# A decoder layer with mixture of experts: a new order of SyncE's loads and stores in the last batch, and a new search of the schedule

## The chip, the cores and the metric

The kernel runs on one core of one Trainium2 chip. The metric is the device time of one execution in microseconds (us). It is one program for the whole layer; every transfer between memory and the core's own buffers is a DMA that an engine's queue asks for.

## What is computed

The input x has 4 batches of 512 tokens with 512 features; a second input, the context, has 256 features. Three sublayers are added to x in turn:

```
x = x + attn(layernorm(x))            # latent attention: x -> 128 -> 64, rope, causal, width 64, 4 x 512 tokens
x = x + mamba(ctx, z=layernorm(x))    # selective scan over 512 steps, 512 channels x 16 states, gated by silu(z)
x = x + moe(layernorm(x))             # 32 experts, top 4 of 2 groups of 4, 512 -> 256 -> 512, capacity 128 rows each
                                      # plus a shared expert 512 -> 512 -> 512 for every token
```

The experts' part, which the change is about, is in the reference:

```
buf = zeros(E, CAP, H).at[flat_e, slot].set(x_rep, mode='drop')
h = silu(einsum('ech,ehf->ecf', buf, w1)) * einsum('ech,ehf->ecf', buf, w3)
ob = einsum('ecf,efh->ech', h, w2)
out = weighted sum over each token's 4 experts of ob ;  shared = silu(x @ gate) * (x @ up) @ down
```

## The kernel before

**Two parts.** The first part goes through the four batches b = 0 to 3. A batch has a front (context projection, convolution, the inputs of the scan), the attention, 64 scan steps (4 channel tiles x 16 states), the gate that multiplies the scan's result (y_gate, then y_add), the second layernorm, the routing, and the shared expert in ffn_gate, ffn_up and ffn_down. One scan step is: ACT makes the decay (L1112), POOL the scan's input (L868, `scan_in`, three buffers), DVE scans (L1442) and multiplies by c (L1451), and PE broadcasts c (L1674) and sums the states (L1683). The second part loops over the 32 experts.

**Who does what at the end of a batch.** PE computes the logits (L1625). DVE chooses four experts for each token (`route`), PE counts the earlier tokens of each expert (`earlier`, L1635 to L1638), DVE makes the slots (`slots`, last L1416). POOL then scatters the tokens' rows into `rows_dram`, sixteen indirect DMAs a batch (L856). PE does the shared expert's gate and up (L1650) for f = 0 to 3, with weights in two buffers, so that the load of f = 2 waits for ffn_up 0 and that of f = 3 for ffn_up 1 (L718). The two halves of the down weights go into the same buffers (L725) after ffn_up 2 and 3. The down projection (L1663) is added to `base` on DVE (L1434, `ffn_add`), and SyncE stores four tiles a batch (L729).

**The expert part.** `ex_w` has 13 places for expert weights, of 1,536 KB each (L507). While the batches run, all 13 hold the first part's buffers: places 0 to 7 the scan's, 8 and 9 those of the gated part, 10 and 11 those of the shared expert, 12 those of the routing. So experts 0 to 9 can be loaded once the last y_gate is done, and 10 to 12 after the last ffn_down. SyncE loads each expert's 128 rows with their weights from `rows_dram` (L756), the first four once all scatters have landed. PE turns the rows (L1708), multiplies by gate and up (L1718), turns the result (L1735) and multiplies by down (L1745); DVE copies it out (L1470); POOL adds it to the output in memory by an indirect DMA (L883). These 32 adding DMAs go one at a time: each waits until the one before has landed (`added`), and the first waits for all sixteen stores (`stored`). From the fifth expert's rows on, SyncE asks for the rows of expert e and then for the weights of expert e + 9, once down projection e - 4 and the token numbers of e - 4 are through.

**What sets the order.** Each engine has one queue that it works through in order. `schedule()` writes the order of the whole first part for all five engines: `needs()` gives for each task what it waits for, `COST` its planned length, `LANDS` how long its transfer is in flight (a fixed time, whatever else is in flight), and `place()` puts tasks on the engines. First it ranks by `due()` and height; then it does so again with ranks by `latest_starts()`. A search repeats this `ROUNDS` times with the planned costs stretched at random (`STRETCH`), and takes the schedule in which the first rows load or the last ffn_down ends earliest. A task in `needs()` of a SyncE task is planned for; the wait in the program itself is in the function that issues it. The tasks of SyncE that are touched:

```
"store": [("ffn_add", b, i)],
"early": [("y_gate", B - 1, CH - 1)], "early_rest": [("early", B - 1, 0), ("down", B - 1, 1)],
"rows": [("scatter", B - 1, TT * TOPK - 1), ("ln2_T", B - 1, TT - 1)],
"late": [("ffn_down", B - 1, TT - 1), ("rows", B - 1, N_R - 1)],
```

`early` issues experts 0 to 5 in one task, `early_rest` 6 to 9 and `late` 10 to 12. In the program only the first expert load of `early` waits (for y_gate), `load_rows` 0 waits for the scatters, and each store for its ffn_add.

Of the kernel before, what the change touches and what calls it, by code (L numbers as in the profile page):

```python
# [24 lines left out]
B, T, D = 4, 512, 512  # L25
TT = T // P
# [3 lines left out]
CH = DI // P  # L30
# [16 lines left out]
N_W, N_R, N_X, N_O = 13, 4, 2, 4  # L47
N_EARLY, N_GATED, N_FFN = 6, 10, 12
# [40 lines left out]
            "slots": 0.6, "ffn_silu": 0.68, "ffn_h": 0.66, "ffn_add": 0.67, "lat_sum": 0.7, "scan": 1.22, "times_c": 0.67},  # L89
    "pool": {"e_rest": 1.5, "log1p": 1.35, "x_bias": 1.35, "ln0_rstd": 1.2, "c_rstd": 1.2, "x1_rstd": 1.6, "ln2_rstd": 1.8,  # L90
             "scatter": 1.35, "scan_in": 1.42},
    "sp": {"ctx": 0.5, "tile": 0.5, "shared": 0.5, "down": 0.5, "store": 0.5, "batch": 0.5, "blank": 1.0, "early": 3.0,
           "early_rest": 2.0, "rows": 0.5, "late": 1.5},
}
ENGINE = {task: engine for engine in COST for task in COST[engine]}

LANDS = {"ctx": 5.0, "tile": 2.8, "shared": 4.5, "down": 4.5, "store": 3.0, "batch": 5.5, "blank": 28.0, "scatter": 3.0,
         "early": 0.0, "early_rest": 0.0, "rows": 3.0, "late": 0.0}
HANDOFF, OWN = 0.2, 0.06

SHARES_PORT = ("conv", "u_gate", "split", "e_round", "dt", "dtu", "c_norm", "rope_add", "g_mul", "route", "slots")
# [1 line left out]
ONLY = {"ln2_mean": range(B - 1), "ln2_var": range(B - 1), "ln2_stats": (B - 1,), "ln2_aggr": (B - 1,)}  # L103
# [1 line left out]
LOOP = ("c_bcast", "state_sum", "decay", "scan", "times_c", "scan_in")  # L105
SIDE_PER_STEP, SIDE_MOST = 1.25, 2.5
GENERAL = (5, 6, 7)
JUSTIFIED, ROUNDS = 8, 6

READER = {  # L110
    "in_proj": "u_copy", "x_proj": "x_copy", "dt_proj": "dt_exp", "b_bcast": "b_copy",
# [13 lines left out]
def needs(task, b, i):  # L125
# [89 lines left out]
        "tile": [("ln0_T", b, i - 2)] if i >= 2 else [("in_proj", b, CH - 1)],  # L215
        "shared": [("ffn_up", b, i - 2)] if i >= 2 else [("ffn_down", b - 1, TT - 1)],
        "down": [("ffn_up", b, KF - 2 + i)],
        "store": [("ffn_add", b, i)],
        "batch": [("store", b - 2, TT - 1)],
        "blank": [("tile", 0, TT - 1)],  # L220
        "early": [("y_gate", B - 1, CH - 1)], "early_rest": [("early", B - 1, 0), ("down", B - 1, 1)],
        "rows": [("scatter", B - 1, TT * TOPK - 1), ("ln2_T", B - 1, TT - 1)],
        "late": [("ffn_down", B - 1, TT - 1), ("rows", B - 1, N_R - 1)],
    }[task]


def jobs():

    per_batch = dict(COUNT, ffn_gate_lo=KF, ffn_up_lo=KF, ffn_down_lo=TT, scatter=TT * TOPK, ctx=1, tile=TT, shared=KF,
                     down=2, store=TT, batch=1)  # L230
    once = {"weff": 0, "wout": 0, "weff_copy": 0, "wout_copy": 0, "lat_sum": 0, "blank": 0, "early": B - 1, "early_rest": B - 1, "late": B - 1}
    every = [(task, b, i) for task, n in per_batch.items() for b in range(B) for i in range(n)]
    every = [j for j in every if j[0] not in once and j[1] in ONLY.get(j[0], range(B))] + [(task, b, 0) for task, b in once.items()] + [("rows", B - 1, i) for i in range(N_R)]
    known = set(every)
    after = {}
    for task, b, i in every:
        wanted = [j for j in needs(task, b, i) if j[1] >= 0 and j[2] >= 0]
        for j in wanted:
            assert j in known, (task, b, i, j)
        n = per_batch.get(task, 1)  # L240
        before = (task, b, i - 1) if i else (task, b - 1, n - 1)
        if before in known:
            wanted.append(before)
        after[(task, b, i)] = wanted
    return after
# [23 lines left out]
STRETCH = {}  # L269
# [12 lines left out]
def latest_starts(after, then, ended):  # L282

    left = {j: len(n) for j, n in then.items()}
    back, free = {}, {engine: 0.0 for engine in COST}
    can, pending = {}, {engine: [] for engine in COST}

    def admit(j):
        can[j] = max([back[n] + cost(n) + lag(j, n) for n in then[j]], default=LANDS.get(j[0], 0.0))
        pending[ENGINE[j[0]]].append(j)  # L290

    for j in after:
        if left[j] == 0:
            admit(j)
    while any(pending.values()):
        best = None
        for engine, waiting in pending.items():
            if not waiting:
                continue
            starts = [(max(can[j], free[engine]), j) for j in waiting]  # L300
            first = min(s for s, _ in starts)
            start, j = min((x for x in starts if x[0] <= first + 0.05), key=lambda x: (-ended[x[1]], x[1]))
            if best is None or start < best[0]:
                best = (start, engine, j)
        start, engine, j = best
        pending[engine].remove(j)
        back[j] = start
        free[engine] = start + cost(j)
        for w in after[j]:
            left[w] -= 1  # L310
            if left[w] == 0:
                admit(w)
    return {j: -back[j] - cost(j) for j in after}


def schedule():

    after = jobs()
    then = {j: [] for j in after}
    for j, wanted in after.items():  # L320
        for w in wanted:
            then[w].append(j)
    def ended_in(trial):
        return max((trial[3][("rows", B - 1, 0)], trial[3][("ffn_down", B - 1, TT - 1)]))

    def justified(trial, passes):
        tried = [trial]
        while trial and len(tried) <= passes:
            ended = {j: e - LANDS.get(j[0], 0.0) for j, e in trial[3].items()}
            trial = place(after, then, latest_starts(after, then, ended))  # L330
            tried.append(trial)
        return [t for t in tried if t]

    found = justified(place(after, then, None), JUSTIFIED)
    draw = np.random.default_rng(1)
    for _ in range(ROUNDS):
        for task in ENGINE:
            STRETCH[task] = draw.uniform(0.85, 1.15)
        ranks = [latest_starts(after, then, {j: e - LANDS.get(j[0], 0.0) for j, e in t[3].items()})
                 for t in justified(place(after, then, None), 3)]  # L340
        STRETCH.clear()
        for rank in ranks:
            found += justified(place(after, then, rank), 2)
    return min(found, key=ended_in)
# [115 lines left out]


ORDER, BANK, BEFORE, ENDS = schedule()


def decoder_layer(nc, x, ctx_t, lat_w, comp_w, qk_w, in_w, xp_w, dtp_w, chan, gate_w, token_b,
                  shared_w, expert_w, const_f, const_b, out, rows_dram):
    stack = ExitStack()
    with stack:
# [5 lines left out]
        def done(task, b, i=0):  # L474

            return S[task], b * COUNT[task] + i + 1
# [27 lines left out]
        late = stack.enter_context(nc.sbuf_tensor("late", [P, 9 * T + T + 2 * P + 3], F32))  # L504

        def load_expert(sp, e, j):
            sp.dma_start(ex_w[:, j, :], expert_w[bass.ts(e, P), :]).then_inc(w_in[j], 16)  # L507

        with ExitStack() as first:
# [35 lines left out]
            def late_sb(*shape):  # L545
                return carve(late, "late", *shape)
# [37 lines left out]
            weff = late_sb(KD, DC)  # L584
            wout = late_sb(D)[0:DC, :]
# [77 lines left out]
            rows = late[:, 0:N_R * ROW].rearrange("p (r w) -> p r w", w=ROW)  # L663
# [13 lines left out]
            def _(sp):  # L677
# [58 lines left out]
                                 rowx[:, 0:1, :].to_broadcast([P, E, ROW])).then_inc(rows_zeroed, 16)  # L736
                    sp.dma_start(out[B * T:B * T + P, :], rowx[:, 1, 0:D]).then_inc(rows_zeroed, 16)

                def early(b, i):

                    sp.wait_ge(*done("y_gate", B - 1, CH - 1))
                    for e in range(N_EARLY):
                        load_expert(sp, e, e)

                def early_rest(b, i):
                    for e in range(N_EARLY, N_GATED):
                        load_expert(sp, e, e)

                def load_rows(b, e):

# [7 lines left out]
                def late_experts(b, i):  # L758

                    sp.wait_ge(*done("ffn_down", B - 1, TT - 1))  # L760
                    for e in range(N_GATED, N_W):
                        load_expert(sp, e, e)

                tasks = dict(rows=load_rows, late=late_experts, ctx=load_ctx, tile=load_tile, shared=load_shared, down=load_down, store=store, batch=load_batch,
                             blank=blank, early=early, early_rest=early_rest)
                for task, b, i in ORDER["sp"]:
                    tasks[task](b, i)

# [1049 lines left out]
```

## Time and profile before

| | |
|---|---|
| time, median of 3 runs | 1114.56 us (1109.82 to 1116.76) |
| the profiled execution | 1114.55 us, of which the span of the profile is 1112.8 us |
| busy: PE, DVE, ACT, POOL | 876.7, 793.1, 479.8, 553.6 us |
| granted TensorE clock, mean | 0.824 |
| moved by DMAs | 109.8 MB |
| expert weights | 32 loads of 1,536 KB |

PE is TensorE's matmuls, DVE VectorE, ACT ScalarE, POOL GpSimd, SP SyncE; a name with a q at its end (SPq) is the queue of that engine's sequencer, which issues DMAs. Times of rows count from the span's start. L12 is line 12 of the kernel. Expert weights and the first part's buffers are both called ex_w in the rows, as they are one tensor, and expert rows and some buffers of the first part are called late. An f32 matmul stands in the rows as two instructions.

### The profile page before, as it was taken

How to read it: one execution, taken by the hardware profiler on the slowest of the kernel's cores; microseconds unless marked ns; L12 is line 12 of the kernel's file. 1: busy time of each engine (PE TensorE's matmuls, PEld its weight loads, DVE VectorE, ACT ScalarE, POOL GpSimd, SP SyncE). 2: the span in 40 equal slices, each digit the busy share in tenths (PEclk: the TensorE clock that was granted, in tenths of full speed). 3: DMA queues.
4: the chain of work that ended last, by engine and by line, in shares of the span. 5: the costliest groups of instructions: out<-in, count | busy, mean ns of one | idle time of the engine just before them, and what ended most of it. 6: DMA issues, size and time to landing. Idle time of an engine off the chain costs nothing. (4 is left out here: it accounts for less than half of the span.)

```text
span 1112.8 us, 11552 instructions
## 1 busy us (share of the span) xinstructions
PE 876.7 (79%) x3258; PEld 491.7 (44%) x3258; DVE 793.1 (71%) x1425; ACT 479.8 (43%) x869; POOL 553.6 (50%) x507
## 2 busy tenths in 40 slices
PE   4676778587998887679869889978859698888991
PEld 1145433364554444555434556444524344333440
DVE  5489898999789999997999899999541122222330
ACT  2674485648654537376437664643200111111220
POOL 5485454865336898653448886367305012221222
PEclk8666688757679998666869996979879899999996
DMA  6440000000001222000001111001646998897542
GB/s 242 181 179 19 19 20 20 0 1 1 1 0 39 77 85 103 22 1 1 20 0 48 54 61 48 20 19 42 277 161 234 345 338 275 270 293 221 97 76 38
DMA packets 35711, 109.82 MB, mean 99 GB/s; under 512 B 7200, under 2 KB 7904, under 8 KB 31552
## 3 DMA queue, kind: packets, MB, share of 16 engines
q1 hardware_dynamic: 25920, 97.71, 24.2%
q0 software_dynamic: 9728, 11.37, 5.9%
q8 instruction: 27, 0.44, 0.2%
q14 instruction: 36, 0.29, 0.1%
HBM read 84.59 MB, written 38.80 MB: 111 GB/s over the span
## 5 line engine op out<-in xcount | busy, mean ns | idle before, releaser
L868 POOL TENSOR_TENSOR ex_w<-ex_w 128x512 f32<-128x512 f32 x256 | 332.9, 1316 | 221.8 <-DVE ex_w L1442 210.3
L1442 DVE TENSOR_TENSOR_SCAN ex_w<-bank,ex_w 128x512 f32<-128x512 f32 x256 | 303.0, 1207 | 3.1 <-POOL ex_w L868 1.2
L1112 ACT ACTIVATE bank<-ex_w,a_neg 128x512 f32<-128x512 f32 x256 | 175.3, 688 | 192.0 <-DVE ex_w L1442 188.3
L1683 PE MATMUL bank<-cf,ex_w 128*128 128x128 f32 x1024 | 188.4, 318 | 3.4 <-DVE ex_w L1451 3.4
L1674 PE MATMUL bank<-late,cb 96*128 96x512 bf16 x256 | 117.5, 462 | 78.2 <-DVE ex_w L1451 78.0
L1683 PEld LDWEIGHTS bank<-cf,ex_w 128*128 128x128 f32 x1024 | 154.5, 167 | 52.6 <-issue 34.2
L1451 DVE TENSOR_TENSOR ex_w<-ex_w,bank 128x512 f32<-128x512 f32 x256 | 164.6, 671 | 8.9 <-PE bank L1683 5.1
L883 POOL DMA_INDIRECT out<-base,ex_token x32 | 49.4, 1545 | 199.0 <-DVE ex_token L1483 143.3
L1650 PE MATMUL bank<-ex_w 128*128 128x512 f32 x256 | 127.2, 632 | 21.6 <-DMA ex_w<-shared_w 14.3
L1718 PE MATMUL bank<-ex_w,late 128*128 128x512 f32 x256 | 126.3, 618 | 1.5 <-ACT late L1127 1.5
L1483 DVE CAST ex_token<-late 128x1 uint32<-128x1 f32 x32 | 4.9, 152 | 130.9 <-DMA out<-base,ex_token 130.9
L856 POOL DMA_INDIRECT rows_dram<-ex_w,slot_i x64 | 64.2, 1003 | 67.7 <-DVE slot_i L1416 52.5
L1674 PEld LDWEIGHTS bank<-late,cb 96*128 96x128 bf16 x256 | 27.8, 109 | 128.0 <-DVE ex_w L1451 115.3
L1650 PEld LDWEIGHTS bank<-ex_w 128*128 128x128 f32 x256 | 48.8, 201 | 73.6 <-issue 61.6
L1718 PEld LDWEIGHTS bank<-ex_w,late 128*128 128x128 f32 x256 | 47.8, 197 | 49.9 <-issue 49.9
L1140 ACT COPY late<-bank 128x256 f32<-128x256 f32 x32 | 11.9, 373 | 119.2 <-PE bank L1735 119.2
L1663 PE MATMUL bank<-ex_w 128*128 128x512 f32 x128 | 60.4, 609 | 2.5 <-issue 1.6
L1745 PE MATMUL bank<-ex_w,late 128*128 128x512 f32 x128 | 60.3, 594 | 0.5 <-ACT late L1140 0.5
L1546 PE MATMUL bank<-cf,ex_w 128*128 128x128 f32 x232 | 42.2, 314 | 19.1 <-ACT ex_w L922 8.7
L1175 DVE SCALAR_TENSOR_TENSOR ex_w<-late,chn_w,ex_w 128x512 f32<-128x512 f32 x48 | 46.0, 958 | 6.8 <-ACT ex_w L932 6.0
L1546 PEld LDWEIGHTS bank<-cf,ex_w 128*128 128x128 f32 x232 | 30.8, 160 | 38.3 <-issue 19.5
L1524 PE MATMUL bank<-ex_w 128*128 128x512 f32 x64 | 34.0, 665 | 10.0 <-DMA cb<-const_b 6.9
(175 smaller groups left out, 1209.2 us busy)
## 6 DMA issues: line engine op xcount, KB each, us to landing
ex_w<-expert_w SPq DMA_DIRECT2D x32, 1536.0 KB, 8.5
ex_w<-shared_w SPq DMA_DIRECT2D x24, 512.0 KB, 3.9
rows_dram<-ex_w SPq DMA_DIRECT2D x1, 8448.0 KB, 25.1
late<-rows_dram SPq DMA_DIRECT2D x32, 264.0 KB, 3.2
base<-x_in SPq DMA_DIRECT2D x4, 1024.0 KB, 6.9
ex_w<-x_in SPq DMA_DIRECT2D x16, 256.0 KB, 2.7
out<-base SPq DMA_DIRECT2D x16, 256.0 KB, 3.0
ex_w<-ctx_t SPq DMA_DIRECT2D x4, 512.0 KB, 3.9
```

The source lines that it names most:

```text
L856: nc.gpsimd.indirect_dma_start(out=rows_dram, out_offset=bass.IndirectOffsetOnAxis(ap=slot_i[:, j:j + 1], axis=0), in_=rowx[:, j // TOPK, ...
L868: nc.gpsimd.tensor_tensor(scan_in[:, k % N_DBU, :], dtu[:, c, :], b_all[:, n, :], ALU.mult).then_inc(S["scan_in"], 1)
L1112: nc.scalar.activation(decay_ps[k % N_DA][:, :], dt_of(b, c), ACT.Exp, scale=a_neg[:, c, n:n + 1]).then_inc(S["decay"], 1)
L1442: V.tensor_tensor_scan(state[:, k % N_H, :], decay_ps[k % N_DA][:, :], scan_in[:, k % N_DBU, :], 0.0, ALU.mult, ALU.add).then_inc(S["scan" ...
L1451: V.tensor_tensor(state_c[:, k % N_HC, :], state[:, k % N_H, :], cb_ps[k % N_CB][:, :], ALU.mult).then_inc(S["times_c"], 1)
L1546: last = nc.tensor.transpose(ps[:, k * P:(k + 1) * P], src(k), ident)
L1650: last = MM(ps[:, :], shw[:, f % 2, which, k * P:(k + 1) * P], xT[:, k, :], start=(k == 0), stop=(k == KD - 1))
L1663: last = MM(ps[:, :], hT[:, f, t * P:(t + 1) * P], sh_down[:, f * D:(f + 1) * D], start=(f == 0), stop=(f == KF - 1))
L1674: MM(cb_ps[k % N_CB][:, :], pick[:, NS + n:NS + n + 1].to_broadcast([96, P]), bc_parts[:, b % 2, :], start=True, stop=True).then_inc(S["c_ ...
L1683: ins = MM(y_ps[:, t * P:(t + 1) * P], src[:, t * P:(t + 1) * P], ident, start=first and t == 0, stop=last and t == TT - 1, is_transpose=True)
L1718: last = MM(hid_ps[e % N_X][:, :], rowsT[:, e % N_X, k * P:(k + 1) * P], ex_w[:, e % N_W, k * F2:(k + 1) * F2], start=(k == 0), stop=(k == ...
L1745: last = MM(down_ps[e % N_X][:, :], hT_e[:, e % N_X, k * P:(k + 1) * P], ex_w[:, e % N_W, KD * F2 + k * D:KD * F2 + (k + 1) * D], start=(k ...
```

## The change

It does four things. `early` becomes ten tasks, one for each expert 0 to 9, each planned after certain shared loads (i is the expert): 0 and 1 after none, 2 to 5 after shared 1, 6 after shared 2, 7 after shared 3, 8 after down 0, 9 after down 1. In the last batch the stores are planned behind the four rows loads. The late experts are planned behind the last store. The search has 16 rounds where it had 6, stretches of 0.7 to 1.3 where they were 0.85 to 1.15, and another seed; so the order of all engines is chosen anew. All transfers keep their sizes, and no instruction is added or taken away.

```diff
-    "sp": {..., "blank": 1.0, "early": 3.0, "early_rest": 2.0, "rows": 0.5, "late": 1.5},
+    "sp": {..., "blank": 1.0, "early": 0.5, "rows": 0.5, "late": 1.5},
...
-JUSTIFIED, ROUNDS = 8, 6
+JUSTIFIED, ROUNDS = 8, 16
...
-        "store": [("ffn_add", b, i)],
+        "store": [("ffn_add", b, i)] + ([("rows", b, N_R - 1)] if b == B - 1 else []),
...
-        "early": [("y_gate", B - 1, CH - 1)], "early_rest": [("early", B - 1, 0), ("down", B - 1, 1)],
+        "early": [("y_gate", B - 1, CH - 1)] + [("shared", B - 1, 1), ("shared", B - 1, 2), ("shared", B - 1, 3), ("down", B - 1, 0), ("down", B - 1, 1)][:max(0, i - N_EARLY + 2) if i >= N_EARLY else int(i >= 2)],
...
-        "late": [("ffn_down", B - 1, TT - 1), ("rows", B - 1, N_R - 1)],
+        "late": [("ffn_down", B - 1, TT - 1), ("rows", B - 1, N_R - 1), ("store", B - 1, TT - 1)],
...
-    draw = np.random.default_rng(1)
+    draw = np.random.default_rng(2)
     for _ in range(ROUNDS):
         for task in ENGINE:
-            STRETCH[task] = draw.uniform(0.85, 1.15)
+            STRETCH[task] = draw.uniform(0.7, 1.3)
...
-                def early(b, i):
-
-                    sp.wait_ge(*done("y_gate", B - 1, CH - 1))
-                    for e in range(N_EARLY):
-                        load_expert(sp, e, e)
-
-                def early_rest(b, i):
-                    for e in range(N_EARLY, N_GATED):
-                        load_expert(sp, e, e)
+                def early(b, e):
+
+                    if e == 0:
+                        sp.wait_ge(*done("y_gate", B - 1, CH - 1))
+                    load_expert(sp, e, e)
```

## Rows read from the trace of the kernel before

**Rows 1.** The page's slices, 40 equal parts of the span.
```profile
DVE  5489898999789999997999899999541122222330
DMA  6440000000001222000001111001646998897542
```
**Rows 2.** The page's chain that ended last, by line.
```profile
DMA out<-base,ex_token 17%; PE bank L1650 2%; DMA ex_w<-shared_w 2%; POOL ex_w L868 2%; PE bank L1663 1%; DMA out<-base 1%; DMA rows_dram<-ex_w,slot_i 1%; DVE ex_w L1442 1%; POOL rows_dram L856 1%; DVE ex_w L1451 1%; PE bank L1683 1%; PE bank L1674 0%; DVE ex_token L1483 0%; POOL ex_w L815 0%; DVE ex_w L1300 0%
```
**Rows 3.** Busy time in the stretch 100 to 788 (engine, busy, instructions).
```profile
100.00:788.00 688.00, 564.04 (x2330) 342.09 (x2330) 640.77 (x1053) 376.77 (x677) 428.03 (x393) 0.80 0.09 29
```
**Rows 4.** The chain in order of time (start, us, what).
```profile
795.64 22.25 DMA ex_w<-shared_w
...
854.71 13.00 DMA rows_dram<-ex_w,slot_i
...
873.63 14.49 DMA out<-base
888.23 0.79 issue
889.02 6.54 DMA out<-base,ex_token
896.43 11.21 DMA out<-base,ex_token
...
1097.30 4.39 DMA out<-base,ex_token
...
1102.56 1.54 POOL out L883
```
**Rows 5.** Timeline of SyncE's queue, 787 to 834.
```profile
787.86 3.10 SPq L507 DMA_DIRECT2D ex_w<-expert_w  x6
...
826.61 7.63 SPq L718 DMA_DIRECT2D ex_w<-shared_w  x2
```
**Rows 6.** Time to landing, by window: 787.5:788.1, 790.6:791.9, 795.6:796.1, 826:827.
```profile
ex_w<-expert_w SPq DMA_DIRECT2D x1, 1536.0 KB, 7.6
...
ex_w<-expert_w SPq DMA_DIRECT2D x1, 1536.0 KB, 24.9
...
ex_w<-shared_w SPq DMA_DIRECT2D x2, 512.0 KB, 22.7
...
ex_w<-shared_w SPq DMA_DIRECT2D x1, 512.0 KB, 3.7
```
**Rows 7.** Timeline of PE, 798 to 871 (last: idle before, releaser).
```profile
798.52 5.24 PE L1625 MATMUL bank<-gw,ex_w 128*128 128x32 f32 x32 [0.88 <-ACT ex_w L1037]
818.03 11.98 PE L1650 MATMUL bank<-ex_w 128*128 128x512 f32 x24 [14.27 <-DMA ex_w<-shared_w]
...
848.51 13.97 PE L1663 MATMUL bank<-ex_w 128*128 128x512 f32 x32 [0.90 <-DVE ex_w L1430]
870.69 1.12 PE L1708 MATMUL bank<-cf,late 128*128 128x128 f32 x4 [8.21 <-DMA late<-rows_dram]
```
**Rows 8.** Timeline of POOL, first of the last batch's 16 scatters.
```profile
835.41 1.10 POOL L856 DMA_INDIRECT rows_dram<-ex_w,slot_i  x1 [41.91 <-DVE slot_i L1416]
```
**Rows 9.** Scatters' landing, windows 846.8:848.0, 854.46:855.66 (10th, 16th).
```profile
rows_dram<-ex_w,slot_i POOLq DMA_INDIRECT x1, 5.0
...
rows_dram<-ex_w,slot_i POOLq DMA_INDIRECT x1, 13.0
```
**Rows 10.** Timeline of DVE, the copy of expert 0's result.
```profile
885.02 0.69 DVE L1470 COPY base<-bank 128x512 f32<-128x512 f32 x1 [0.80 <-PE bank L1745]
```
**Rows 11.** The page's costliest groups, scan and product.
```profile
L1442 DVE TENSOR_TENSOR_SCAN ex_w<-bank,ex_w 128x512 f32<-128x512 f32 x256 | 303.0, 1207 | 3.1 <-POOL ex_w L868 1.2
L1451 DVE TENSOR_TENSOR ex_w<-ex_w,bank 128x512 f32<-128x512 f32 x256 | 164.6, 671 | 8.9 <-PE bank L1683 5.1
```
**Rows 12.** Timeline of POOL, 760 to 763, batch 2's scatters in the loop.
```profile
760.04 1.01 POOL L856 DMA_INDIRECT rows_dram<-ex_w,slot_i  x1 [0.17 <-issue]
761.08 1.28 POOL L868 TENSOR_TENSOR ex_w<-ex_w 128x512 f32<-128x512 f32 x1
```

More of the change, by code:

```diff
@@ L91 @@
              "scatter": 1.35, "scan_in": 1.42},
-    "sp": {"ctx": 0.5, "tile": 0.5, "shared": 0.5, "down": 0.5, "store": 0.5, "batch": 0.5, "blank": 1.0, "early": 3.0,
-           "early_rest": 2.0, "rows": 0.5, "late": 1.5},
+    "sp": {"ctx": 0.5, "tile": 0.5, "shared": 0.5, "down": 0.5, "store": 0.5, "batch": 0.5, "blank": 1.0, "early": 0.5,
+           "rows": 0.5, "late": 1.5},
 }
@@ L97 @@
 LANDS = {"ctx": 5.0, "tile": 2.8, "shared": 4.5, "down": 4.5, "store": 3.0, "batch": 5.5, "blank": 28.0, "scatter": 3.0,
-         "early": 0.0, "early_rest": 0.0, "rows": 3.0, "late": 0.0}
+         "early": 0.0, "rows": 3.0, "late": 0.0}
 HANDOFF, OWN = 0.2, 0.06
@@ L230, in jobs @@
                      down=2, store=TT, batch=1)
-    once = {"weff": 0, "wout": 0, "weff_copy": 0, "wout_copy": 0, "lat_sum": 0, "blank": 0, "early": B - 1, "early_rest": B - 1, "late": B - 1}
+    once = {"weff": 0, "wout": 0, "weff_copy": 0, "wout_copy": 0, "lat_sum": 0, "blank": 0, "late": B - 1}
     every = [(task, b, i) for task, n in per_batch.items() for b in range(B) for i in range(n)]
-    every = [j for j in every if j[0] not in once and j[1] in ONLY.get(j[0], range(B))] + [(task, b, 0) for task, b in once.items()] + [("rows", B - 1, i) for i in range(N_R)]
+    every = [j for j in every if j[0] not in once and j[1] in ONLY.get(j[0], range(B))] + [(task, b, 0) for task, b in once.items()] + [("rows", B - 1, i) for i in range(N_R)] + [("early", B - 1, i) for i in range(N_GATED)]
     known = set(every)
@@ L764, in _ @@
                 tasks = dict(rows=load_rows, late=late_experts, ctx=load_ctx, tile=load_tile, shared=load_shared, down=load_down, store=store, batch=load_batch,
-                             blank=blank, early=early, early_rest=early_rest)
+                             blank=blank, early=early)
                 for task, b, i in ORDER["sp"]:
```

## The prediction

> **What bounds the kernel now.** I read the page's slices first. DVE is full to about 780 us, the memory traffic of the weights fills the slices after it, and DVE has little left in the last quarter [rows 1]. Then the chain that ended last, by line: its largest entry by far is the DMA that adds expert rows to the output, 17% of the span, and shared weights come next among the DMAs [rows 2]. So there are two regimes. In the loop part, DVE does 640.8 us of work in the 688 us from 100 to 788 [rows 3]: it is bound by DVE, whose idle there is 47.2 us. In the expert part 32 adding DMAs follow one another, from the first at 889.02 to the last at 1102.56, 213.5 us, each waiting for the one before [rows 4].
>
> Between the two, in order of time, the chain shows what the change touches [rows 4]: 22.25 us of a shared-weight DMA from 795.64, 13.00 us of landing of the last scatter at 854.71, and 14.49 us for the last store at 873.63. The SyncE timeline says why [rows 5]. At 787.86 it asks for six experts in one go and only at 795.64 for the shared weights f = 0 and 1. The landings [rows 6]: the first expert after 7.6 us, the sixth after 24.9, the shared pair after 22.7, where the same load on an empty queue takes 3.7. On PE [rows 7] the logits begin at 798.52 and last 5.24, so end at 803.76; the gate matmuls begin at 818.03, after 14.27 us of idle. All that PE does later for the last batch stands behind this: the slot counts (they sit after the first 24 gate/up matmuls), and with them DVE's slots and POOL's sixteen scatters. After the last down projection (ends 862.48) PE idles again, 8.21 us, for the expert rows, which wait for the last scatter.
>
> **The change part by part.** The profiled execution took 1114.55 us, of which 1112.80 are span; the remaining 1.75 is kept. The median of the three runs is 1114.56, so the two agree.
>
> *1. Six experts at once become two.* By the new conditions experts 0 and 1 need only the gate of the last y, 2 to 5 also the shared load 1, 6 the load 2, 7 the load 3, 8 and 9 the two down loads. I need the rate of a full queue: from the first expert's landing (787.86 + 7.6 = 795.5) to the chain's end of the shared wait (795.64 + 22.25 = 817.9) came five experts (7.86 MB), the shared pair (1.05) and two stores (0.52), 9.4 MB in 22.4 us: 0.42 MB/us [rows 4, 6]. One expert is then 3.75 us, a shared load 1.25, a store or a row tile 0.63. New order: experts 0 and 1 landed at 799.2, the two stores 800.5, shared 0 and 1 at 801.7 and 803.0. That is before the logits end, so PE goes on at 803.8 and the 14.27 us go.
>
> *2. What is late next.* Experts 2 to 5 are issued at once behind shared 1 and keep the queue full to 818.6. Shared 2 is asked for 8.6 us after the gates begin (826.61 against 818.03) [rows 5, 7], at 812.4, and lands at 819.8. PE wants it after 32 matmuls and the counts: 11.98 + 0.35 + 3.5 us, 819.6. Stall 0.2. Shared 3, asked for at 819.4 behind expert 6, lands near 825 to 826 and is wanted at 826.8: none. Down 1 is the worst placed: asked for near 834, behind experts 7 and 8, with the scatters now in the same 16 engines. Without the scatters' bytes it lands at 835 to 836; with twelve of them (3.2 MB, 7.5 us) at 842 to 843. PE wants it at 836.4. Bounds 0 and 6.5 us; I take the middle, 3, since no row shows which queue gives way. Last down projection: 862.48 - 14.27 + 0.2 + 3 = 851.4.
>
> *3. Scatters.* They hang on the counts, so their first moves from 835.41 to 821.1 and the last issue from 854.71 to 840.4 [rows 4, 8]. Bytes asked for after 803.0: eight experts 12.6 MB, four shared 2.1, a store 0.3, sixteen scatters of 264 KB 4.3: 19.3 MB at 0.42 are 46 us, so all is landed at 849. Rows need 3.0 us from that landing to PE's first transpose (854.71 + 13.00 = 867.7 to 870.69) [rows 4, 7]: PE starts the experts at 852, behind its own 851.4; I write 852.5, which is 18.2 us earlier. Experts 6 to 9 no longer lie over the end of the scatters only: in the kernel before they came with landings that rose from 5.0 us to 13.0 [rows 9].
>
> *4. Stores behind the rows, late experts behind the stores.* The last store went out behind experts 10 to 12 and took 14.49 us; three issues are about 0.4 us each and cost nothing moved. Asked for near 853, with only rows and stores ahead, it should need about what a store on a free queue does, 0.63 us of data and some 3 us as for the shared load [rows 6], and the rows loads ahead, so about 858. It no longer decides: the first adding DMA then waits for its data. The copy of expert 0's result begins at 885.02 and lasts 0.69, 15.0 us after PE's start [rows 7, 10]; POOL needs another 0.8 [rows 4]. First add: 852.5 + 15.8 = 868.3 against 889.02, a gain of 20.7 us. So the stores' new place is worth 2.5 of it (18.2 come from PE). Experts 10 to 12 wait now for the last ffn_add; they land before 872, and are wanted some 60 us later. Queued behind SyncE's new waits are only these and the expert rows from the fifth on, which need the first down projection anyway.
>
> *5. The chain of adds.* It is 213.5 us for 31 links and none of it is touched: nineteen expert loads still accompany it, one per link. Its pace beside these loads is 7.4 us (889.02 to 896.43) against 5.3 without (1097.30 to 1102.56) [rows 4]. Bounds: if the earlier experts 10 to 12 leave the first links cleaner, one link's 2.1 us less; if they fall on the first links, three expert loads' time, 11.2 us more, the way they fell on the last store. I take 0, as the first link starts after their landing in both kernels. Sum: span 1112.8 - 20.7 = 1092.1, plus 1.75: **1094 us**.
>
> *6. The new search.* Sixteen rounds and wider stretches choose a new order on all five engines for all four batches. No row shows another order. The cost table for the loop is the same and DVE's work is the same; only its idle time can move. Bounds: all 47.2 us gone below [rows 3], or the POOL stall of the slower rival above. I take 0: DVE waits only 3.1 us before its scans over the whole run [rows 11], which leaves little to find and a sign that orders of this kind cover the loop.
>
> **A rule weighed.** The scatters beside experts 6 to 9 landed ever later, 5.0 us for the tenth and 13.0 for the sixteenth: 8.0 us over six, so one every 1.28 + 1.33 = 2.6 us (issue 1.28 apart: 835.41 to 854.71 over 15) [rows 4, 8, 9]. The Trainium skill, DMA: Bandwidth & Descriptors, section Queues, rings and completion order, says that each engine takes turns among its queues packet by packet; the trace agrees in that the scatters neither stop nor keep their pace. It speaks against the sum of part 3, which shares bytes only: by it every scatter next to a full queue pays, which is the first rival.
>
> **The rivals.** (a) *The scatters crawl.* Now all sixteen run beside expert loads, seven before. 16 x 2.6 = 41.8 us from 821.1: landed at 862.9, PE at 865.9, first add 881.7, gain 7.3, time 1107. For it: the rate just worked out [rows 9]. Against: the expert bytes are through by 849, and what remains then goes at the idle pace. It needs the queue to stay full throughout. (b) *The search finds a better loop.* A quarter of DVE's idle, 12 us, gives 1082. For it: two and a half times the rounds. Against: the 3.1 us of waits at the scans. (c) *The slower side: scatters block POOL in the loop.* POOL makes the scan's input and also issues sixteen scatters a batch, 1.28 us apart, 20.4 us. The kernel before puts scan inputs between them while the loop runs (a scan input at 761.08 after a scatter at 760.04) [rows 12]. An order that issues a batch's sixteen in one block in mid-loop starves DVE for 20.4 less three buffered inputs of 1.88 us each (1207 + 671 ns) [rows 11], 14.8 us. One block leaves a gain (1109); two, 29.6 us, give 1124, slower than before; the turn is at 20.7 us. Against: POOL's cost of a scatter is in the table and did not change. (d) *The loads do not move*, as the planner is free to place experts 2 to 5 late or the shared pair early: then the shared pair waits for two experts at most in any order the conditions allow, and the time stays between 1094 and 1100, inside the forecast's own range.
>
> **How the numbers follow.** Forecast 0.57 (its own range 1088 to 1102: 3.5 us around from down 1, a few from the order); (a) 0.13; (b) 0.17; (c) one block 0.06, two or more 0.07. A measurement of this kernel tells about 1%, 11 us. Faster by more than that, under 1103.4: the forecast, (b) and 0.02 of (a), together 0.76. Within: the rest of (a) 0.11, one block 0.06 and a lesser share of two blocks 0.02, together 0.19. Slower: 0.05. Range 1078 to 1109: (b) with a third of the idle below, (a) and one block above.
>
> **What would show it.** Right: PE's idle after the logits under 2 us, the first gates near 804; no pause of 8 us before the expert rows, the first transpose at 850 to 856; the last store landed before expert 0's copy; the first add at 866 to 872 and 213 us from there to the last. Landings of scatters above 13 us, or a gap in PE before the second half of the down projection, would be (a). The time of the last y gate, 787.86 before, shows the search by itself: every us there is one in the result. The prediction is wrong if that time moves by over 10 us, if the first add stays above 880, or if the adds take more than 220 us.

## The result and the profile after

The changed kernel took 1107.49 us in the median of 15 runs against 1114.57 for the kernel before, ratio 0.9942 with the 95% interval [0.9917, 0.9968]. It is faster, but by 7 us where 20.6 had been forecast. The time lies inside the stated range, 1078 to 1109, near its upper end; by the prediction's bound of 1% it is no change. The ratios and intervals of this text leave out slow executions, those over 1.5% above the fastest of their kernel, such as one of the changed kernel's fifteen (1115.25 us) and one of the four of half_pool_new below (1088.51 us).

The profiled execution took 1102.19 us, span 1100.4. Its steps beside those of the kernel before:

| | before | after | difference |
|---|---|---|---|
| last y_gate done, first expert asked for | 787.86 | 799.92 | +12.1 |
| from there to the first adding DMA | 101.16 | 79.72 | -21.4 |
| from the first to the last adding DMA | 213.54 | 210.60 | -2.9 |
| span | 1112.8 | 1100.4 | -12.4 |

The second line is the tail that SyncE's order was to shorten: 20.7 us were forecast for it. The first line is what took the gain away again. SyncE's queue in the changed kernel (timeline, start and length in us), which answers to [rows 5]:

```profile
799.92 0.81 SPq L507 DMA_DIRECT2D ex_w<-expert_w  x2
802.55 0.81 SPq L718 DMA_DIRECT2D ex_w<-shared_w  x2
804.06 0.94 SPq L729 DMA_DIRECT2D out<-base  x2
805.04 2.02 SPq L507 DMA_DIRECT2D ex_w<-expert_w  x4
825.86 0.33 SPq L718 DMA_DIRECT2D ex_w<-shared_w  x1
826.25 0.42 SPq L507 DMA_DIRECT2D ex_w<-expert_w  x1
...
860.67 1.75 SPq L752 DMA_DIRECT2D late<-rows_dram  x4
862.46 4.41 SPq L729 DMA_DIRECT2D out<-base  x4
866.92 1.41 SPq L507 DMA_DIRECT2D ex_w<-expert_w  x3
```

Two experts go out, then the shared pair. PE's timeline shows what it is worth (the bracket is the idle time before the group and its releaser), against [rows 7]:

```profile
812.05 3.38 PE L1646 MATMUL bank<-ex_w 128*128 128x512 f32 x4 [1.76 <-DMA ex_w<-shared_w]
815.26 4.08 PE L1621 MATMUL bank<-gw,ex_w 128*128 128x32 f32 x32
819.15 10.11 PE L1646 MATMUL bank<-ex_w 128*128 128x512 f32 x20
...
851.81 13.97 PE L1659 MATMUL bank<-ex_w 128*128 128x512 f32 x32 [0.90 <-DVE ex_w L1426]
865.62 0.60 PE L1704 MATMUL bank<-cf,late 128*128 128x128 f32 x4
```

The wait of 14.27 us is 1.76 us, and the 8.21 us before the expert rows are gone: L1704 follows the down projection without idle time. The new order also put four gate matmuls ahead of the logits. These end at 819.34, 19.4 us after the last y_gate. On POOL the first adding DMA now waits for data (its releaser is a DVE cast, which stands just behind the copy that it needs) and no longer for a store:

```profile
837.06 1.09 POOL L852 DMA_INDIRECT rows_dram<-ex_w,slot_i  x1 [31.49 <-DVE slot_i L1412]
...
856.31 0.97 POOL L852 DMA_INDIRECT rows_dram<-ex_w,slot_i  x1 [0.30 <-issue]
879.64 1.59 POOL L879 DMA_INDIRECT out<-base,ex_token  x1 [22.36 <-DVE ex_token L1479]
```

Then the loop part. Busy time up to the last y_gate, the columns those of [rows 3] (PE, PEld, DVE, ACT, POOL), first the kernel before:

```profile
0.00:787.86 787.86, 621.83 (x2507) 369.82 (x2508) 706.48 (x1133) 429.32 (x760) 486.80 (x455) 0.79 0.14 47
```

then the changed one:

```profile
0.00:799.92 799.92, 622.48 (x2519) 364.22 (x2520) 718.72 (x1134) 427.77 (x760) 486.17 (x455) 0.81 0.14 47
```

DVE does the same tasks (one record more, an ffn_add of 0.7 us that falls before the end of the stretch) and is busy 12.2 us longer; its idle time is 81.4 us in one and 81.2 in the other. So the new order doesn't make DVE wait more: its instructions got longer. Some groups shrank, more grew. Two of the three that grew most, in the kernel before (busy us, mean ns):

```profile
L1259 DVE TENSOR_SCALAR ex_w<-ex_w,mvc,rs 128x64 f32<-128x64 f32 x16 | 7.6, 536 | 0.0
L1273 DVE TENSOR_TENSOR ex_w<-ex_w 64x512 f32<-64x512 f32 x8 | 5.5, 682 | 0.1
```

and the same two after:

```profile
L1255 DVE TENSOR_SCALAR ex_w<-ex_w,mvc,rs 128x64 f32<-128x64 f32 x16 | 9.2, 634 | 0.0
L1269 DVE TENSOR_TENSOR ex_w<-ex_w 64x512 f32<-64x512 f32 x8 | 9.2, 1151 | 0.1
```

The adds of the rope take 1151 ns in the mean instead of 682 for the same 64x512 elements: 655 to 1653 ns each, where each took 673 to 689. Together the two groups make 5.3 of the 12.2 us. Groups that read a bank of the matmul's memory keep their length (ffn_h: 677 ns in one, 678 in the other).

### The profile page after: what moved, and what is told of

The parts are those of the page before. It is cut to its first block and busy times, and to the rows that moved or that the text cites. A ratio compares the mean times of both kernels' runs of the same rounds, so it can differ in the third digit from the quotient of the medians.

```text
span 1100.4 us, 11552 instructions
## 1 busy us (share of the span) xinstructions
PE 870.6 (79%) x3258; PEld 483.0 (44%) x3258; DVE 804.1 (73%) x1425; ACT 478.4 (43%) x869; POOL 553.2 (50%) x507
## 5 line engine op out<-in xcount | busy, mean ns | idle before, releaser
L1679 PE MATMUL bank<-cf,ex_w 128*128 128x128 f32 x1024 | 189.6, 319 | 4.6 <-DVE ex_w L1447 4.6
L1679 PEld LDWEIGHTS bank<-cf,ex_w 128*128 128x128 f32 x1024 | 155.3, 167 | 52.0 <-issue 28.8
L1646 PE MATMUL bank<-ex_w 128*128 128x512 f32 x256 | 131.5, 651 | 5.5 <-DVE prod L1397 2.1
L1714 PE MATMUL bank<-ex_w,late 128*128 128x512 f32 x256 | 121.4, 598 | 1.5 <-ACT late L1123 1.5
L1542 PE MATMUL bank<-cf,ex_w 128*128 128x128 f32 x232 | 47.4, 343 | 27.9 <-ACT ex_w L918 13.3
L1659 PE MATMUL bank<-ex_w 128*128 128x512 f32 x128 | 61.2, 615 | 2.0 <-DVE ex_w L1426 1.5
L1741 PE MATMUL bank<-ex_w,late 128*128 128x512 f32 x128 | 60.6, 595 | 0.5 <-ACT late L1136 0.5
L1542 PEld LDWEIGHTS bank<-cf,ex_w 128*128 128x128 f32 x232 | 35.2, 179 | 48.5 <-issue 30.8
L1520 PE MATMUL bank<-ex_w 128*128 128x512 f32 x64 | 36.1, 718 | 12.8 <-DMA cb<-const_b 7.0
```

The source lines that it names most:

```text
L1542: last = nc.tensor.transpose(ps[:, k * P:(k + 1) * P], src(k), ident)
L1646: last = MM(ps[:, :], shw[:, f % 2, which, k * P:(k + 1) * P], xT[:, k, :], start=(k == 0), stop=(k == KD - 1))
L1659: last = MM(ps[:, :], hT[:, f, t * P:(t + 1) * P], sh_down[:, f * D:(f + 1) * D], start=(f == 0), stop=(f == KF - 1))
L1679: ins = MM(y_ps[:, t * P:(t + 1) * P], src[:, t * P:(t + 1) * P], ident, start=first and t == 0, stop=last and t == TT - 1, is_transpose=True)
L1714: last = MM(hid_ps[e % N_X][:, :], rowsT[:, e % N_X, k * P:(k + 1) * P], ex_w[:, e % N_W, k * F2:(k + 1) * F2], start=(k == 0), stop=(k == ...
L1741: last = MM(down_ps[e % N_X][:, :], hT_e[:, e % N_X, k * P:(k + 1) * P], ex_w[:, e % N_W, KD * F2 + k * D:KD * F2 + (k + 1) * D], start=(k ...
```

## The experiments

**The two halves apart.** Four kernels were measured together. Three of them keep the order of PE, ACT, DVE and POOL to the task, as the search of the kernel before gives it, and only rearrange SyncE's list afterwards; the early experts are one task each, as in the change. `_behind(order, tasks, anchor)` takes the tasks out of the list and puts them right behind the anchor.

```diff
 ORDER, BANK, BEFORE, ENDS = schedule()      # needs(), search and seed as before
...
+sp = _behind(sp, [("early", L, e) for e in range(2, 6)], ("store", L - 1, TT - 1))
+for e, anchor in ((6, ("shared", L, 2)), (7, ("shared", L, 3)), (8, ("down", L, 0)), (9, ("down", L, 1))):
+    sp = _behind(sp, [("early", L, e)], anchor)
+sp = _behind(sp, [("store", L, t) for t in range(TT)] + [("late", L, 0)], ("rows", L, N_R - 1))
+ORDER["sp"] = sp
```

The whole tail on the old order:

> The order of PE, ACT, DVE and POOL is that of the kernel before, to the task; only SyncE's queue has the new places of experts, stores and late experts. Theory (the tail gains what was forecast, the search gives half of it back): last y_gate at 788 as before, first add at about 868, time 1094, ratio to before 0.981 to 0.984. Rival (the search is neutral and the shorter tail of the one profiled execution was luck, or came with the new order of PE): last y_gate at 788, first add above 876, ratio 0.990 to 0.996.

Measured: 1092.7 us, ratio 0.9806 [0.977, 0.9843]. The theory holds for the time and against its rival, whose ratio began at 0.990, and the prediction's 1094 would have been right to 1.3 us for this kernel. That closeness is partly luck. In the profiled execution the last y_gate is at 793.91, 6 us later than expected, the first add at 869.95, and from one to the other are 76.0 us, 4.4 less than forecast.

The new order with the old tail (the mirror image of the list above, applied to the changed kernel):

> The order of PE, ACT, DVE and POOL is that of the changed kernel, SyncE's queue has experts, stores and late experts of the last batch in the places of the kernel before (six experts at once ahead of the shared pair, four after the last down load, last store behind the late experts). Theory: last y_gate near 800, as in the changed kernel, then a tail as long as before (101 us to the first add): time 1125 to 1128, ratio 1.009 to 1.013. Rival (the search is neutral): last y_gate 786 to 792 and ratio 0.997 to 1.003.

Measured: 1129.13 us, ratio 1.0129 [1.0097, 1.0161], last y_gate at 800.63, DVE busy 718.45 us until then. The theory holds; the time is 1 us above the expected ones, and from the last y_gate to the first add are 105.8 us (800.63 to 906.38) where 101 were expected. The wait for the shared pair is back with the old list, as PE's timeline shows:

```profile
827.45 3.75 PE L1662 MATMUL bank<-ex_w 128*128 128x512 f32 x4 [16.45 <-DMA ex_w<-shared_w]
```

So the search costs 1129.1 - 1114.2 = 14.9 us by this pair, and 1107.5 - 1092.7 = 14.8 by the other pair (the changed kernel against the tail on the old order, measured apart, with the kernel before at 1114.6 and 1114.2 beside them); the tail gives 21.5 and 21.6. The two parts add up.

Where do the 14.8 us lie? The two profiles of the new order have the last y_gate at 799.9 and 800.6, the five of the old order at 787.9 to 797.8, in the mean 791.5: 8.7 us later, of which DVE's busy time makes 12.2 more and its idle time 3.5 less. Another 3.7 us come behind the last y_gate: with the new tail, the first add follows it after 79.7 us in the new order and after 76.0 in the old one. The four gate matmuls ahead of the logits, 3.4 us with 1.8 us of wait before them, fit that, though no run moved them alone: the logits end 19.4 us after the last y_gate instead of 15.8, the first scatter goes out after 37.1 instead of 33.6, and PE starts on the experts after 65.7 instead of 62.0. Some 2 us are in neither, which is within the scatter of single profiles.

The experts' places alone (the first three added lines):

> Order of the kernel before on the four compute engines; only the ten early experts go to their new places, stores and late experts stay. Theory: the experts carry nearly all, as the last store then lands about 869, when the first expert's result is ready too: first add 868 to 870, ratio 0.982 to 0.986. Rival (the last store behind the late experts is what counts): first add 874 or later, ratio 0.987 to 0.992.

Measured: 1090.92 us, ratio 0.9785 [0.9754, 0.9816]; the first add is at 868.97, released by the last store, which goes out behind the three late experts and takes 15.1 us to land. The first add came where the theory had it; the ratio came out lower than its 0.982 to 0.986.

The stores' and late experts' places alone (the added line with `store`, with six experts at once and four after the last down load):

> Order of the kernel before on the four compute engines and for the ten early experts; only stores and late experts go to their new places. Theory: the first add waits for its data instead of the last store, 2.5 us earlier: first add 886 to 887, ratio 0.996 to 0.999. Rival (the stores bring the whole of the 14.5 us that the chain shows): first add near 877, ratio 0.987 to 0.991.

Measured: 1117.61 us, ratio 1.0025 [0.9998, 1.0052]. From the last y_gate to the first add are 98.6 us (797.77 to 896.39), 2.5 less than before and just what was forecast, and the first add waits for its data. It comes 10 us later than expected because the last y_gate does; the last section shows why. The time shows nothing of the 2.5 us: the ratio missed the theory's 0.996 to 0.999 and is nearer to a loss. Nor does it between the whole tail and the experts alone: 76.0 us from y_gate to first add against 79.8, but medians of 1092.7 and 1090.9 with overlapping intervals. Whether the stores' move is worth its 2.5 to 4 us on average is left open; it isn't more.

**Does the gating behind the shared pair matter?** Experts 6 to 9 go out with 2 to 5:

```diff
-for e, anchor in ((6, ("shared", L, 2)), ...): sp = _behind(sp, [("early", L, e)], anchor)
+sp = _behind(sp, [("early", L, e) for e in range(6, 10)], ("early", L, 5))
```

> Order of the kernel before on the four compute engines and the new tail on SyncE, but experts 6 to 9 go out at once with 2 to 5 behind shared load 1, ahead of shared loads 2 and 3 and the down loads. Theory (a shared load waits 3.75 us for each expert queued before it): shared 2 lands about 15 us later than with the gating, PE idles 12 to 15 us ahead of gate 2, time 1102 to 1107, ratio 0.989 to 0.994. Rival (the order of the loads behind the first pair does not matter, since the expert bytes have to come in anyway before the rows): time within 4 us of 1092.7, ratio 0.977 to 0.984.

Measured: 1106.49 us, ratio 0.9937 [0.9903, 0.9972], 13.8 us above the gated version, as the theory had it and not the rival. First the gate of f = 2 on PE in the gated version, and then from its list of DMA issues how long the load was in flight (last number):

```profile
827.25 13.97 PE L1674 MATMUL bank<-ex_w 128*128 128x512 f32 x32 [1.37 <-DMA ex_w<-shared_w]
```

```profile
ex_w<-shared_w SPq DMA_DIRECT2D x1, 512.0 KB, 8.5
```

and the same with all ten experts ahead:

```profile
837.85 16.32 PE L1673 MATMUL bank<-ex_w 128*128 128x512 f32 x32 [16.92 <-DMA ex_w<-shared_w]
```

```profile
ex_w<-shared_w SPq DMA_DIRECT2D x1, 512.0 KB, 24.1
```

15.6 us more in flight for four experts more, 3.9 us each; the forecast had 3.75. PE's idle, 16.92 us, is a little over the expected 12 to 15.

**Why DVE's instructions got longer.** If they are stretched by POOL's work beside them, then less work on POOL must shrink both the stretch and the difference between the orders. The same cut in both kernels. It leaves out half of the scan's input, which stays zero, so what they compute isn't the layer; no instruction of DVE changes (the diff shows what changes, `settle` waits for the memset):

```diff
+settle(nc.gpsimd.memset(scan_in[:, :, :], 0.0))
-nc.gpsimd.tensor_tensor(scan_in[:, k % N_DBU, :], dtu[:, c, :], b_all[:, n, :], ALU.mult)
+nc.gpsimd.tensor_tensor(scan_in[:, k % N_DBU, 0:T // 2], dtu[:, c, 0:T // 2], b_all[:, n, 0:T // 2], ALU.mult)
```

> The kernel before, but POOL multiplies only the first 256 of 512 columns of each scan input (the other half of the scan's input stays zero, so the computation is cut there); one memset of the three buffers is added at the start. Theory (DVE instructions on two SBUF operands are stretched while POOL works, and that is what the new order makes worse): DVE's busy time up to the last y_gate falls from 706 us by 5 us or more, to 701 or less, and by less than in the kernel with the new order. Rival (the stretch has nothing to do with POOL's work): it stays within 2 us of 706.

> The changed kernel with the same cut of POOL's multiplication to 256 columns. Theory: DVE's busy time up to the last y_gate falls from 719 us to 706 or less, so that the gap between new and old order, 12.2 us now, shrinks to 6 or less, and the changed kernel's order loses less than half of the 12 to 15 us that it loses now; in time this kernel is then 14 us or more faster than the cut old one. Rival (the gap comes from which tasks stand beside each other on DVE, whatever POOL does): gap 10 to 14 us as now, time 5 to 9 us faster than the cut old one.

The busy times up to the last y_gate, with the cut, old order:

```profile
0.00:773.60 773.60, 616.21 (x2507) 365.88 (x2508) 685.32 (x1133) 429.39 (x760) 352.43 (x456) 0.80 0.14 48
```

and new order:

```profile
0.00:780.46 780.46, 618.32 (x2519) 361.32 (x2520) 690.51 (x1134) 427.48 (x760) 351.13 (x456) 0.81 0.14 48
```

DVE's busy time fell by 21.2 us in the old order and by 28.2 in the new one. The gap went from 12.2 to 5.2 us. In time this is less sharp. The ratios are 0.9848 [0.9815, 0.9882] and 0.9657 [0.9589, 0.9724], 21 us apart with some 8 us of uncertainty (an estimate from the two intervals), over the 14 that were expected. The tail alone gives 21.5, so of the search's 14.8 us about nothing is left, within those 8 us. The medians of four runs each are 1099.34 and 1080.19 us; the new order's runs spread from 1071.91 to 1088.51, and its profile is of the longest, whose span is only 13.3 us shorter than the old order's. The rope's adds in the new order, 1151 ns before the cut, are:

```profile
L1270 DVE TENSOR_TENSOR ex_w<-ex_w 64x512 f32<-64x512 f32 x8 | 7.1, 882 | 0.1
```

The timelines show the meeting itself. In the kernel before, POOL's scan input is through before a pair of rope adds begins (DVE's line, then POOL's):

```profile
273.56 1.40 DVE L1273 TENSOR_TENSOR ex_w<-ex_w 64x512 f32<-64x512 f32 x2
271.94 1.27 POOL L868 TENSOR_TENSOR ex_w<-ex_w 128x512 f32<-128x512 f32 x1 [0.61 <-DVE ex_w L1442]
```

In the changed kernel it begins 0.16 us into the pair, and both take longer:

```profile
275.38 2.33 DVE L1269 TENSOR_TENSOR ex_w<-ex_w 64x512 f32<-64x512 f32 x2
275.54 1.62 POOL L864 TENSOR_TENSOR ex_w<-ex_w 128x512 f32<-128x512 f32 x1 [4.69 <-DVE ex_w L1438]
```

So it is in all four batches: the pair takes 2.33 or 2.34 us with a scan input beside it, 1.39 or 1.40 without.

Shown, then: the longer busy time comes from POOL's tensor instructions beside DVE's. The Trainium skill, SBUF — State Buffer, section Who interferes with whom, says that a DVE instruction with two inputs in SBUF contends with a GpSimd instruction that reads SBUF, and calls the ports that the two share an exclusive lock. The runs agree: the rope's adds, with two SBUF inputs, are stretched, ffn_h, with one of its inputs in a bank, isn't, and half the POOL work takes away 28.2 us. But two such inputs aren't needed: L1255, whose only tensor input is in SBUF, went from 634 ns to 443 with the cut.

**Is every new order bad, and does the planner know?** It knows of the meeting: `SHARES_PORT` in both kernels lists eleven DVE tasks, among them rope_add and c_norm, the two groups above, and `place()` starts none of them beside a POOL task. Its plan keeps them apart; the chip's times drift from the plan, and in the changed kernel they met. Three more kernels keep the change's `needs()` and vary the search only. The planner's own end of the schedule puts the five orders at +2.2 (the old one), 0 (the changed kernel), +3.5, +8.4 and +13.3 us.

```diff
-JUSTIFIED, ROUNDS = 8, 16      # seed 2, stretch 0.7 to 1.3
+JUSTIFIED, ROUNDS = 8, 6       # seed 1, stretch 0.85 to 1.15
```

> The changed kernel with the search as it was before: 6 rounds, seed 1, stretches of 0.85 to 1.15. Its order differs from both others. The planner puts its end 8.4 us after that of the changed kernel. Theory (the planner does not see what decides the loop's time, so its end says nothing within 10 us): the last y_gate may lie anywhere from 785 to 805 and the tail is 76 to 81 us as in all kernels with the new tail, so that time minus last y_gate is 299 to 303 us as in the changed kernel. Rival (the planner's differences hold on the chip): 8 us slower than the changed kernel, 1114 to 1118, ratio 1.000 to 1.004.

Measured: 1094.18 us, ratio 0.98 [0.9732, 0.9868], the last y_gate at 792.25. The planner put it 8.4 us behind the changed kernel; it is 13.3 us ahead. Its span less its last y_gate is 302.4 us against 300.5, inside the theory's 299 to 303.

The other two change only the seed (to 1), and only the stretches (back to 0.85 to 1.15):

> The changed kernel with seed 1 instead of 2 in the search, all else as changed. The planner puts the end 13.3 us after that of the changed kernel, the latest of all five orders. Theory (the planner's end does not tell the orders apart; what does is DVE's busy time up to the last y_gate, which goes with how DVE and POOL fall on each other): time within 12 us of the changed kernel's on either side, and over the orders it follows DVE's busy time, 706 us giving about 1093 and 719 about 1107, so roughly time = 1093 + (busy - 706) x 1.1, within 5 us. Rival (the planner is right): 13 us slower than the changed kernel, about 1120, ratio 1.003 to 1.009.

> The changed kernel with the old stretches of 0.85 to 1.15 in the search and seed 2 and 16 rounds kept. The planner puts the end 3.5 us after that of the changed kernel. Theory: time = 1093 + (DVE busy to the last y_gate - 706) x 1.1 within 5 us, whatever the planner says. Rival (the planner is right): 1109 to 1113, with DVE's busy time not following.

| order | planner's end against the changed kernel's | DVE busy to last y_gate | last y_gate | median |
|---|---|---|---|---|
| old, tail by hand | +2.2 | 706.4 | 793.9 | 1092.7 |
| 6 rounds, seed 1, narrow | +8.4 | 706.2 | 792.3 | 1094.2 |
| 16 rounds, seed 2, narrow | +3.5 | 708.1 | 799.9 | 1105.2 |
| 16 rounds, seed 1, wide | +13.3 | 705.4 | 800.1 | 1106.0 |
| the changed kernel | 0 | 718.7 | 799.9 | 1107.5 |

The planner's end ranks none of this: its best order is the slowest. But my formula fell too. It gave 1092 and 1095 for the two new kernels, and they took 1106.03 (ratio 0.9929 [0.9904, 0.9953]) and 1105.19 (0.9927 [0.9896, 0.9958]), though DVE is busy no longer than in the old order. In their profiles the time lies in DVE's idle time: 94.7 and 91.8 us to the last y_gate. DVE's product in the narrow one, where [rows 11] has 8.9 us of idle:

```profile
L1447 DVE TENSOR_TENSOR ex_w<-ex_w,bank 128x512 f32<-128x512 f32 x256 | 164.3, 670 | 16.6 <-PE bank L1670 9.3 <-PE bank L1679 3.2 <-issue 2.6
```

and in the one with seed 1:

```profile
L1447 DVE TENSOR_TENSOR ex_w<-ex_w,bank 128x512 f32<-128x512 f32 x256 | 164.1, 669 | 18.8 <-PE bank L1679 8.3 <-issue 5.4 <-PE bank L1670 4.8
```

More of the wait is for PE here, but one profile of the old order, that of the stores alone, has 91.6 us of idle time too, and in this row 13.4, of which 12.6 for PE. So the cause of these two medians is open. The time of the last y_gate parts the five orders into the same two groups as the medians; since it moves by 10 us between profiles of one order, that is weak as well.

## Why the prediction was right and wrong, point by point

*The bound and the mechanism of the tail* were right: the shared pair behind six experts, PE's later work behind it, then the chain of adds, untouched. The gain from last y_gate to first add was forecast at 20.7 us and measured at 21.4 in the changed kernel and 25.1 (101.2 - 76.0) on the old order, where every term can be set beside the forecast. Most of the difference between the two is the changed kernel's later logits. The terms on the old order:

- Part 1, the 14.27 us: gone. The logits end 15.8 us after the last y_gate and the gates follow at once.
- Part 2, the stall for shared 2: 1.37 us, forecast 0.2. The stall for down 1: none, forecast 3 between bounds of 0 and 6.5. The lower bound was the truth.
- Part 3, PE's start on the experts: 62.0 us after the last y_gate (793.91 to 855.93), forecast 64.6.
- Part 4, from there to the first add: 14.0 us, forecast 15.8. The first eight expert matmuls take 3.67 us there and in the changed kernel. In the kernel before they took 5.15: after the 8.21 us of idle time the clock was mostly at its lower level, 1.2 GHz (granted 0.54 in the stretch 871 to 876).
- Part 5, the chain: 210.6 us in the changed kernel, 213.5 taken over. Over all twelve profiles it lies between 210.6 and 219.5, with no pattern in the changes.
- Rival (a), crawling scatters: fell. In the changed kernel they were on their way during the experts' loads, the rows were asked for 4.4 us after the last scatter was issued (856.31 to 860.67), and PE did not wait for them.

*Part 6 is the step that failed.* It put the new search at 0, between 47.2 us of gain and a POOL stall, because DVE "waits only 3.1 us before its scans". That row is idle time, and the loss came in busy time, where the part said that "DVE's work is the same". The work was; its duration was not. DVE's busy time was taken as fixed by the number of instructions, although what stands beside an instruction changes its length (536 ns in the mean for 128x64 elements beside 682 for 64x512 should have been a warning, and so should `SHARES_PORT`). Measured in place of 0: 14.8 us by the medians, and 12.2 us more of DVE's busy time. A second, smaller part of the loss, 3.7 us, lies in the tail, which part 2 took over with PE's order unchanged although the search was free to move the logits. Rival (c) had the direction, a loss in the loop, but not the mechanism: a block of scatters would have starved DVE, and DVE's idle time did not grow (81.4 and 81.2 us); it is POOL's multiplications beside DVE's instructions that cost. Rival (b), a better loop from more rounds, fell in all three kernels with 16 rounds (1105 to 1107 us against 1092.7 on the old order). The prediction's own sign, a last y_gate that moves by over 10 us, came: it moved by 12.1. That the time still lies inside the stated range is chance; the range went up to 1109 for crawling scatters or one block of them, and neither happened.

*The chances.* 0.76 for faster by over 1% rested on a distribution for the search that was too narrow: of the four new orders tried, three cost 12 to 15 us, the changed kernel's among them. The sum should have carried that as its largest uncertainty and not as a side term.

A version that beats both kernels is the old order with the experts' new places: 1090.9 us, or 1092.7 with the stores moved too.

## What to carry to other kernels

Ask for what the critical engine needs next before what it needs later, when both share one queue: here every 1.5 MB load ahead costs the waiting engine 3.9 us, and spreading ten of them between the small loads was worth 2%. When a local repair reruns a global search, separate the two: pin the old order and apply the repair to it by hand, since the reshuffle alone cost more than half of the repair here. And don't trust a planner's last per cent: this one keeps tasks apart that stretch each other, but only at the times of its plan, from which the chip's times drift. Measure several of its orders in several runs each, and compare an engine's busy time in their traces and not only its waits.

## What the runs showed of the hardware

The same order of instructions doesn't take the same time in each execution, and the traces show where. In the kernel before and in the one with only its stores moved, whose compute engines have identical lists, SyncE asks for batch 3's x at 680.49 and 680.30 us; the next shared load comes at 713.16 in one and at 721.65 in the other. Between them lies this stretch, with the granted clock as third number from the end, first the kernel before:

```profile
690.00:710.00 20.00, 19.81 (x71) 9.74 (x70) 18.96 (x61) 14.05 (x38) 12.09 (x10) 0.88 0.00 1
```

then the other:

```profile
690.00:710.00 20.00, 19.99 (x56) 11.00 (x56) 13.27 (x28) 8.40 (x24) 12.27 (x10) 0.50 0.00 0
```

PE is busy nearly all the time in both, but in the second its clock stays at the lower level, 1.2 GHz, through the attention's small matmuls, and rises to 2.4 GHz only after 710 us. From x to the next shared load it takes 41.35 us instead of 32.67, 8.7 more: more than the whole result of this change. In that execution this stretch is bound by PE (DVE is busy 13.27 of 20 us), while a reader of the slices would say DVE. The other profiles of the old order fall on the same two values: 32.7 us with the experts alone and with ten experts ahead, 41.3 with the whole tail. The three with the short stretch have the last y_gate at 787.9 to 789.2 us, the two with the long one at 793.9 and 797.8, and DVE's busy time is constant to 0.4 us over all five. So one pair of profiles (spans 12.4 us apart) and the medians (7.1) can differ as they do here.
